# A graph layer kernel: the code for wide spans of targets moves from the main loops to a flagged phase at the end of each layer

## The chip, the cores and the metric

One NeuronCore of a Trainium2 chip runs the kernel. The time is that of one execution on the device in microseconds (us). The engines are named as in the profile: PE is TensorE's matmuls, PEld its weight loads, DVE VectorE, ACT ScalarE, POOL GpSimd, SP SyncE; a name with a q behind it (PEldq, DVEq) marks instructions that the engine's sequencer handles by itself, such as register loads, waits and branches.

## The reference

There are 12,500 nodes with 128 features and 200,000 edges with 64 features, sorted by target `dst`. The targets are drawn as 12500 u^2, so that low nodes have many edges and high nodes few. After a layer norm with relu, two message-passing layers follow, and the result is added to the input.

```
h = relu(layernorm(x))
for layer in (1, 2):
    msg = concat(h[src], edge_attr) @ W_msg.T        # 200000 x 192 -> 128
    agg = segment_sum(msg, dst, 12500)
    h   = gru(agg, h)                                # gates r, z, n from 6 products of 128 x 128
out = x + h
```

The kernel sums before it multiplies: it keeps `segment_sum(h[src])` and `segment_sum(edge_attr)` and applies `W_msg` to the sums.

## The kernel before

**Data.** `aggT` (128 features x nodes) and `edgeT` (64 x nodes) hold the sums in SBUF, with features on partitions. `hr` holds all node rows of the present layer. Small integer tables lie in row 64 of `edgeT`: `base_i` (each group's smallest target), `extra_i` (how many further windows a group needs), `npass_i` (how many further passes a block needs), `window_base` and `window_wide` (a block's smallest target, and whether its targets span more than a window), and `ready_i` (which chunks of nodes are complete after which step). They are made in the setup from `dst`, on VectorE with small matmuls that turn and spread them. From the setup VectorE goes on to the layer norm; the normalised rows are stored to `h_table` in DRAM, and the gathers read them from there.

**Two ways to sum.** The first 78 groups of 512 edges (`DENSE`, the nodes with many edges) are summed without a gather, in blocks of 24 tiles of 128 edges: one-hot matrices of source and target are multiplied to a small count matrix (`build_pack`, PE L607, copied by ScalarE at L1186), and that is multiplied with `hr` (`multiply`, PE L614). Each of 13 iterations of a layer does one block, in 8 slices spread over the iteration, and at the end a window matmul (`window_of_block`, L688) and an addition (`add_block`, L1028) bring it to `aggT`. The other 313 groups (the last with 320 edges) are gathered: GpSimd issues four indirect DMAs for each (`gather`, L532) into a ring of six slots `rows`, VectorE makes a one-hot matrix of the 80 targets from the group's smallest on (`onehot_of`, L938 and L941), TensorE multiplies (`group`, L657), and VectorE adds the 80 columns to `aggT` (`add_window`, L998 for the edge sums, L1001 for the row sums). A slot is free when TensorE's last matmul of its group has counted `group_summed`. In layer 0 the edge features are summed too (`attr_sums`, L640), for the dense groups in `attr_group`.

**Order.** All engines run a loop of 13 iterations, written out inside for 30 groups in layer 0 and 24 in layer 1. After every sixth gathered group and at the iteration's end each engine asks `ready_i` which chunks of 250 nodes are complete (`ready_chunks`, L338 to L341) and computes them (`chunk`: transposes L718 and L729, products of the sums L733 and L734, gates L737 to L746 on TensorE; activations and copies on ScalarE; L1082 to L1093 on VectorE). Every chunk's output is stored. Layer 1's gathers wait for all of layer 0's outputs. After the loop comes the last group of 320 edges (`TAIL`) and the chunks that are left (`last_chunks`).

**The unusual inputs.** A group whose targets span more than 80 nodes needs further windows, a tile of a block whose targets span more than 5 nodes needs the block again with shifted targets, and a block whose targets span more than one window of 128 is added tile by tile. Each place tests for this in the loop. TensorE and VectorE load `extra_i` for each group and branch (`extra_windows`: L620 and L621 on TensorE, L960 and L961 on VectorE). TensorE, VectorE and ScalarE load `npass_i` at each block's end and branch (`again`: L693 and L694, L1036 and L1037, L1203 and L1204). VectorE loads `window_wide` (L1021) and has two branches around the two ways to add a block (L1026 and L1029). `group` has the test behind its waits:

```
pe.wait_ge(rows_loaded[rr], rows_n * (16 * TILES) + 16 * TILES)
extra_windows(r, rr, g, parts, True)
for j in range(TILES):
    mm = nc.tensor.matmul(ps_win[r % 2][:, 0:WIN], rows[0:parts, rr, j, :], ...)
```

The loops' ends on TensorE and VectorE are L748 and L1104.

## Time and profile before

| | us |
|---|---|
| runs | 3688.25, 3702.47, 3693.58 |
| median | 3693.58 |
| the profiled execution | 3698.19 |
| its span | 3696.4 |

```profile
PEclk9887988887887887887876768777877877887887
...
## 3 DMA queue, kind: packets, MB, share of 16 engines
q0 software_dynamic: 80128, 164.07, 17.7%
...
q8 instruction: 360, 5.90, 0.7%
q14 instruction: 398, 3.26, 0.3%
```

### The profile page before, as it was taken

How to read it: one execution, taken by the hardware profiler on the slowest of the kernel's cores; microseconds unless marked ns; L12 is line 12 of the kernel's file. 1: busy time of each engine (PE TensorE's matmuls, PEld its weight loads, DVE VectorE, ACT ScalarE, POOL GpSimd, SP SyncE). 2: the span in 40 equal slices, each digit the busy share in tenths (PEclk: the TensorE clock that was granted, in tenths of full speed). 3: DMA queues.
4: the chain of work that ended last, by engine and by line, in shares of the span. 5: the costliest groups of instructions: out<-in, count | busy, mean ns of one | idle time of the engine just before them, and what ended most of it. 6: DMA issues, size and time to landing. Idle time of an engine off the chain costs nothing.

```text
span 3696.4 us, 82116 instructions
## 1 busy us (share of the span) xinstructions
PE 2875.1 (78%) x20436; PEld 2565.0 (69%) x20437; DVE 1493.4 (40%) x4420; ACT 1004.8 (27%) x2006; POOL 2479.5 (67%) x2528
## 2 busy tenths in 40 slices
PE   1887988898898888888876777777877787787786
PEld 1776877787787686777756667666766676676675
DVE  6444444444444443434332334333433443343342
ACT  5122222222232322232331222222322232232232
POOL 2777777776776675756607777777777766676661
PEclk9887988887887887887876768777877877887887
DMA  7333333333333232323315222222222222222221
GB/s 173 85 86 83 95 86 87 86 87 75 84 88 79 74 84 68 87 68 74 79 26 115 56 59 57 59 60 60 62 59 62 62 56 57 61 58 54 60 55 28
DMA packets 371230, 267.78 MB, mean 72 GB/s; under 512 B 240088, under 2 KB 330016, under 8 KB 370472
## 3 DMA queue, kind: packets, MB, share of 16 engines
q0 software_dynamic: 80128, 164.07, 17.7%
q1 hardware_dynamic: 266086, 71.80, 9.7%
q10 hardware_dynamic: 24258, 22.75, 2.2%
q8 instruction: 360, 5.90, 0.7%
q14 instruction: 398, 3.26, 0.3%
HBM read 239.14 MB, written 19.20 MB: 70 GB/s over the span
## 4 chain that ended last, share of the span: by engine, by line
PE 54%; issue 17%; DVE 7%; POOL 7%; DVEq 7%; ACT 4%; ACTq 2%; DMA 2%; POOLq 0%; SPq 0%
PE ps_v L614 16%; PE ps_win L657 13%; POOL rows L532 7%; PE ps_win L640 6%; PE ps_c L607 3%; PE ps_q L607 3%; DVEq L992 3%; PE ps_a L737 2%; DVEq L960 2%; PE ps_c L739 2%; PE ps_c L741 2%; ACTq L1223 1%; PE ps_b L742 1%; PE ps_d L744 1%; PE ps_d L746 1%
## 5 line engine op out<-in xcount | busy, mean ns | idle before, releaser
L532 POOL DMA_INDIRECT rows<-h_table,idx x1252 | 1229.5, 982 | 598.9 <-issue 394.8
L532 POOL DMA_INDIRECT rows<-x_table,idx x1252 | 1228.6, 981 | 522.0 <-issue 426.8
L657 PE MATMUL ps_win<-onehot,rows 128*128 128x80 f32 x5008 | 844.7, 321 | 295.4 <-issue 279.7
L657 PEld LDWEIGHTS ps_win<-onehot,rows 128*128 128x128 f32 x5008 | 745.7, 228 | 371.8 <-issue 359.6
L614 PE MATMUL ps_v<-hr,a_blk 125*120 125x128 f32 x5200 | 809.4, 328 | 0.0
L614 PEld LDWEIGHTS ps_v<-hr,a_blk 125*120 125x120 f32 x5200 | 789.5, 236 | 0.0
L1186 ACT COPY a_blk<-ps_q 125x390 f32<-125x390 f32 (+1 forms) x416 | 220.7, 530 | 1243.7 <-PE ps_q L607 1120.2
L927 DVE SCALAR_TENSOR_TENSOR v_hot<-v_cur,lane 128x390 bf16<-128x390 f32 (+1 forms) x834 | 422.7, 544 | 0.0
L640 PE MATMUL ps_win<-onehot,attr 128*64 128x80 f32 x3128 | 340.3, 264 | 104.2 <-issue 80.6
L1001 DVE TENSOR_TENSOR aggT<-aggT,ps_win 128x80 f32 x626 | 144.2, 230 | 661.3 <-PE ps_win L657 539.6
L640 PEld LDWEIGHTS ps_win<-onehot,attr 128*64 128x64 f32 x3128 | 280.4, 157 | 143.1 <-issue 99.8
L998 DVE TENSOR_TENSOR edgeT<-edgeT,ps_win 64x80 f32 x391 | 89.7, 229 | 710.6 <-PE ps_win L657 434.0
L941 DVE TENSOR_TENSOR onehot<-lane,rel 128x320 f32<-128x320 f32 x706 | 348.9, 494 | 25.9 <-DVE rel L938 1.9
L607 PE MATMUL ps_q<-v_hot,lo_hot 128*125 128x65 bf16 (+1 forms) x2496 | 234.8, 235 | 101.6 <-DVE v_hot L927 97.7
L607 PEld LDWEIGHTS ps_q<-v_hot,lo_hot 128*125 128x125 bf16 x2496 | 209.0, 156 | 118.3 <-DVE v_hot L927 114.9
L1186 ACT ACT_TABLE_LOAD x104 | 133.4, 1283 | 461.6 <-PE ps_q L607 446.0
L607 PE MATMUL ps_c<-v_hot,lo_hot 128*125 128x65 bf16 (+1 forms) x2496 | 247.3, 240 | 6.2 <-DVE v_hot L927 6.2
L1082 DVE SCALAR_TENSOR_TENSOR r_sb<-ps_a,bT,r_sb 128x250 f32<-128x250 f32 x100 | 47.8, 478 | 493.5 <-ACT r_sb L1253 291.2
L1186 ACT COPY a_blk<-ps_c 125x390 f32<-125x390 f32 (+1 forms) x416 | 220.0, 529 | 17.5 <-PE ps_c L607 12.2
L607 PEld LDWEIGHTS ps_c<-v_hot,lo_hot 128*125 128x125 bf16 x2496 | 210.3, 160 | 11.0 <-DVE v_hot L927 8.2
L718 PE MATMUL ps_d<-ident,m_sb 128*125 128x128 f32 x200 | 54.7, 361 | 170.4 <-issue 122.0
L938 DVE TENSOR_SCALAR rel<-dst_in,base_all 128x4 f32<-128x4 int32 x706 | 175.0, 248 | 4.2 <-DMA dst_in<-in_dst_dram 2.3
(161 smaller groups left out, 2027.3 us busy)
## 6 DMA issues: line engine op xcount, KB each, us to landing
attr<-in_edge_attr_dram SPq DMA_DIRECT2D x390, 128.0 KB
rows<-h_table,idx POOLq DMA_INDIRECT x1252
rows<-x_table,idx POOLq DMA_INDIRECT x1252
dst_in<-in_dst_dram SPq DMA_DIRECT2D x702, 2.0 KB
idx<-in_src_dram SPq DMA_DIRECT2D x624, 2.0 KB
x_table<-out_sb ACTq DMA_DIRECT2D x50, 125.0 KB
attr<-in_x_dram ACTq DMA_DIRECT2D x50, 125.0 KB
out_dram<-out_sb ACTq DMA_DIRECT2D x50, 125.0 KB
```

The costliest lines, as they stand in the source:

```text
L532: nc.gpsimd.indirect_dma_start(out=rows[0:parts, s, j, :], out_offset=None, in_=table[:, :], in_offset=bass.IndirectOffsetOnAxis(ap=idx[0: ...
L607: mm = nc.tensor.matmul((ps_q, ps_c)[k % 2][0:QUART, j * wide:(j + 1) * wide], lo_hot[:, k * PACK + j, :], v_hot[:, k % 2, j, 0:wide], sta ...
L614: mm = nc.tensor.matmul(ps_v[0:VC, 0:H], a_blk[:, t - slice_at[sl], :], hr[:, t, :], start=(t == 0), stop=(t == NT - 1))
L640: mm = nc.tensor.matmul(ps_win[r % 2][0:D, WIN:2 * WIN], attr[0:parts, r, j, :], onehot[0:parts, r % 2, j, :], start=(j == 0), stop=(j == ...
L657: mm = nc.tensor.matmul(ps_win[r % 2][:, 0:WIN], rows[0:parts, rr, j, :], onehot[0:parts, r % 2, j, :], start=(j == 0), stop=(j == TILES - 1))
L927: return nc.vector.scalar_tensor_tensor(out=v_hot[:, k % 2, :, 0:wide], in0=cur[:, k * PACK:(k + 1) * PACK].unsqueeze(2).to_broadcast([P, ...
L938: nc.vector.tensor_scalar(rel[:, s % 2, :], dst_in[:, s, :], float(N), base_all[:, bass.ds(g, 1)], ALU.min, ALU.subtract).then_inc(rel_rea ...
L941: nc.vector.tensor_tensor(onehot[:, s % 2, :, :], lane[:, 0:WIN].unsqueeze(1).to_broadcast([P, TILES, WIN]), rel[:, s % 2, :].unsqueeze(2) ...
L992: base = dve.value_load(base_i[0:1, bass.ds(g, 1)], min_val=0, max_val=N)
L998: ins = nc.vector.tensor_tensor(e, e, ps_win[s % 2][0:D, WIN:2 * WIN], ALU.add)
L1001: ins = nc.vector.tensor_tensor(a, a, ps_win[s % 2][:, 0:WIN], ALU.add)
L1186: return nc.scalar.copy(a_blk[:, 0:n, k * PACK * W:(k + 1) * PACK * W].rearrange("p h (j w) -> p j h w", w=W), (ps_q, ps_c)[k % 2][0:QUART ...
```

## The change

The tests leave the loops. A flag `over_i` is made in the setup: it is 1 if any group spans more than 80 nodes, or any block has a tile wider than 5 or is wider than a window. Where a block is unusual, its targets in the window matmul are moved out of reach (`vrel` plus 1000), so that its ordinary addition adds nothing, and `npass_i` counts its passes from 1. At the end of each layer, after the last group and ahead of the last chunks, each engine loads the flag once and branches over one phase (`overflow`), which loads the unusual groups again from DRAM, gathers them, adds their further windows, and repeats the unusual blocks. With the flag set, all chunks wait until the end of the layer (`over_need`). `add_block` loses its branches. For the flag the setup gets `tm_b` (the tiles' passes spread over 120 columns and so partitions), `spans`, and small steps behind them; the table `ready_i` is now asked of TensorE after these and not before. VectorE waits for its last window addition ahead of its flag test.

The diff, without the phase's own body for VectorE and ScalarE (the code of `extra_windows` and `again`, moved with new buffers):

```diff
+        def over_groups(eng, n_done, group):
+            def one(g, parts, sent):
+                n = eng.value_load(extra_i[0:1, bass.ds(g, 1)], min_val=0, max_val=N)
+                with eng.If(n > 0):
+                    group(g, parts, sent, n, eng.snap(n_done, min_val=0, max_val=1 << 16))
+                    eng.reg_add(n_done, n_done, 1)
+            with eng.Fori(0, DENSE) as g:
+                one(g, P, False)
+            with eng.Fori(DENSE, FULL) as g:
+                one(g, P, True)
+            one(FULL, REST, True)
...
+        def overflow(eng, body):
+            any_over = eng.value_load(over_i[0:1, 0:1], min_val=0, max_val=1)
+            with eng.If(any_over > 0):
+                body()
...
@@ SyncE
+                sp.wait_ge(over_done, done + 1)
+                sp.dma_start(dst_in[0:parts, 0, :], edges(dst, g, parts)).then_inc(over_dst, 16)
...
                     sp.dma_start(dst_in[0:REST, r, :], edges(dst, FULL, REST)).then_inc(dst_loaded[r], 16)
+                overflow(sp, lambda: over_body(layer))
...
@@ GpSimd
                 gather(0, 0, REST)
...
+                overflow(pool, lambda: over_groups(pool, over_count, over_gather))
@@ TensorE
-                mm = nc.tensor.matmul(ps_v[0:1, at], tm[:, k:k + 1], turn, start=True, stop=True)
+                mm = nc.tensor.matmul(ps_v[0:VC, at], tm_b[:, k, :], turn, start=True, stop=True)
...
                     pe.wait_ge(rows_loaded[rr], rows_n * (16 * TILES) + 16 * TILES)
-                    extra_windows(r, rr, g, parts, True)
...
                     hot_wait(p)
-                    extra_windows(r, None, g, P, False)
...
+                def over_body():
+                    pe.wait_ge(acc_free, (layer + 1) * ITERS + 1)
+                    pe.wait_ge(window_added, ORDERED[0] + layer * ORDERED[1] + 1)
+                    over_groups(pe, over_count, over_group)
+                    over_blocks(pe, over_block)
+                    pe.wait_ge(over_restored, layer + 1)
...
                             window_of_block(blk)
-                            again(it, blk)
...
+                group(TAIL[layer], 0, 0, REST, ITERS * (SUBS + 1), gather_use(layer, ITERS, 0))
+                overflow(pe, over_body)
                 last_chunks(pe, ...)
@@ VectorE, setup
+            nc.vector.tensor_copy(tm_b, tm[:, :].unsqueeze(2).to_broadcast([TROWS, TCOLS, VC]))
...
-            chained(nc.vector.tensor_tensor(max_all[0:1, :], max_all[0:1, :], base_all[0:1, :], ALU.subtract))
+            chained(nc.vector.tensor_tensor(spans[:, :], max_all[:, :], base_all[:, :], ALU.subtract))
+            nc.vector.tensor_reduce(over[:, 0:1], spans[0:VC, :], AX.X, ALU.max)
...
+            chained(nc.vector.tensor_scalar(over[:, 0:1], over[:, 0:1], WIN - 0.5, None, ALU.is_ge))
...
-            nc.vector.tensor_scalar(bend[:, :], bend[:, :], need[:, 0:1], None, ALU.is_ge).then_inc(need_ready, 1)
...
-            nc.vector.tensor_copy(window_wide, v_max[0:1, :])
-            own = v_work[:, 0:1, 0:ITERS].rearrange("p o b -> p (o b)")
-            chained(nc.vector.tensor_scalar(own, vrel[:, :], -1.0, own_row[:, 0:1], ALU.mult, ALU.add))
-            chained(nc.vector.tensor_tensor(own, own, v_max[:, :], ALU.mult))
-            nc.vector.tensor_tensor(vrel[:, :], vrel[:, :], own, ALU.add)
+            nc.vector.tensor_scalar(v_bad[:, :], v_pass[:, :], 0.5, None, ALU.is_ge)
+            chained(nc.vector.tensor_tensor(v_bad[:, :], v_bad[:, :], v_max[:, :], ALU.max))
+            nc.vector.scalar_tensor_tensor(out=v_pass[:, :], in0=v_pass[:, :], scalar=1.0, in1=v_bad[:, :],
+                                           op0=ALU.add, op1=ALU.mult)
+            nc.vector.scalar_tensor_tensor(out=vrel[:, :], in0=v_bad[:, :], scalar=OFF, in1=vrel[:, :],
+                                           op0=ALU.mult, op1=ALU.add)
+            chained(nc.vector.tensor_reduce(over[:, 1:2], v_bad[:, :], AX.X, ALU.max))
+            nc.vector.tensor_copy(npass_i, v_pass[0:1, :])
+            chained(nc.vector.tensor_tensor(over[:, 0:1], over[:, 0:1], over[:, 1:2], ALU.max))
+            nc.vector.tensor_copy(over_i, over[0:1, 0:1])
+            chained(nc.vector.tensor_scalar(over_need[:, :], over[:, 0:1], float(STEPS + 1), None, ALU.mult))
+            chained(nc.vector.tensor_tensor(need[0:VC, :], need[0:VC, :], over_need[:, :], ALU.max))
+            nc.vector.tensor_scalar(bend[0:VC, :], bend[0:VC, :], need[0:VC, 0:1], None, ALU.is_ge).then_inc(need_ready, 1)
             dve.wait_ge(ready_ps_ready, 1)
@@ VectorE, loops
                     base = dve.value_load(base_i[0:1, bass.ds(g, 1)], min_val=0, max_val=N)
-                    extra_windows(p, s, g, parts, base, sent)
                     added_before(p)
...
-                    wide = dve.value_load(window_wide[0:1, bass.ds(it, 1)], min_val=0, max_val=1)
                     at = dve.value_load(window_base[0:1, bass.ds(it, 1)], min_val=0, max_val=N)
                     added_before(place(layer, it, len(order(layer))))
                     dve.wait_ge(v_summed, blk + 1)
-                    dve.sem_inc(block_seen, 1)
-                    with dve.If(wide < 1):
-                        a = aggT[:, bass.ds(at, XWIN)]
-                        nc.vector.tensor_tensor(a, a, ps_v[:, 256:256 + XWIN], ALU.add).then_inc(acc_free, 1)
-                    with dve.If(wide > 0):
-                        add_tiles(tile_base, it * BT).then_inc(acc_free, 1)
+                    a = aggT[:, bass.ds(at, XWIN)]
+                    nc.vector.tensor_tensor(a, a, ps_v[:, 256:256 + XWIN], ALU.add).then_inc(acc_free, 1)
...
                             add_block(it, blk)
-                            again(it, blk)
...
                 add_window(TAIL[layer], FULL, 0, REST, True)
+                added_before(TAIL[layer] + 1)
+                overflow(dve, over_body)
                 last_chunks(dve, chunk)
@@ ScalarE
                             keep_acc().then_inc(v_kept, 1)
-                            again(it, blk)
...
+                overflow(act, lambda: over_blocks(act, over_block))
                 last_chunks(act, chunk)
```

## Rows read from the trace of the kernel before

**Rows 1.** The page: busy time, share of the span and instructions of each engine.
```profile
PE 2875.1 (78%) x20436; PEld 2565.0 (69%) x20437; DVE 1493.4 (40%) x4420; ACT 1004.8 (27%) x2006; POOL 2479.5 (67%) x2528
```

**Rows 2.** By line, GpSimd, five stretches: count | busy, mean ns | idle before.
```profile
L532 POOL DMA_INDIRECT rows<-h_table,idx x480 | 469.3, 978 | 187.7 <-issue 177.7 <-PE ps_win L657 9.4 <-PE ps_win L640 0.6
L532 POOL DMA_INDIRECT rows<-h_table,idx x288 | 284.1, 986 | 116.3 <-issue 82.8 <-PE ps_win L657 27.3 <-DMA idx<-in_src_dram 6.2
L532 POOL DMA_INDIRECT rows<-h_table,idx x484 | 476.1, 984 | 294.8 <-issue 134.2 <-PE ps_win L657 117.8 <-DMA idx<-in_src_dram 42.8
L532 POOL DMA_INDIRECT rows<-x_table,idx x768 | 752.1, 979 | 300.1 <-issue 287.0 <-PE ps_win L657 13.1
L532 POOL DMA_INDIRECT rows<-x_table,idx x485 | 477.5, 984 | 222.2 <-issue 140.2 <-PE ps_win L657 82.0
```

**Rows 3.** Timeline, setup and first gather.
```profile
28.11 0.56 DVE L834 TENSOR_REDUCE aggT<-aggT 128x1 f32<-128x392 f32 x1
...
86.65 1.14 POOL L532 DMA_INDIRECT rows<-h_table,idx  x1 [39.63 <-issue]
```

**Rows 4.** The waits by total, GpSimd: total us, times, longest.
```profile
POOL rows L532 <- issue: 821.6, 2357, 61.7
```

**Rows 5.** By source line, the group test: duration ns min/median/max, first and last start.
```profile
L620 PEldq TENSOR_LOAD <-edgeT x704: 297/302/494, 94.5 to 3655.4; - x176
L621 PEldq COMPARE_BRANCH  x704: 208/218/383, 95.4 to 3656.0; - x176
```

**Rows 6.** By source line, the block test, the loop's end and the load behind.
```profile
L694 PEldq COMPARE_BRANCH  x26: 3410/3836/4335, 219.3 to 3641.0; - x26
...
L748 PEldq COMPARE_BRANCH  x26: 73/3628/4205, 225.4 to 3655.2; - x26
...
L1036 DVEq SEQ_ASSERT  x26: 23/23/23, 224.9 to 3644.2; - x26
...
L338 DVEq TENSOR_LOAD <-edgeT x104: 300/305/1056, 123.6 to 3647.2; - x104
```

**Rows 7.** Timeline, 1416 to 1424: start, duration us, instruction, idle before.
```profile
1419.13 0.39 ACT L1243 COPY h_rows<-hr 125x256 f32 x1
...
1420.64 0.29 DVE L1028 TENSOR_TENSOR aggT<-aggT,ps_v 128x128 f32 x1 [1.29 <-issue]
...
1422.39 0.76 PE L718 MATMUL ps_d<-ident,m_sb 128*125 128x128 f32 x2 [5.93 <-issue]
...
1423.36 1.05 PE L733 MATMUL ps_b<-aggT,wT 128*128 x2
```

**Rows 8.** Waits of TensorE, 1291 to 1440 (total, times, longest); last row from the timeline.
```profile
PE ps_win L640 <- issue: 5.8, 4, 3.8
...
PE ps_q L607 <- DVE v_hot L927: 3.7, 3, 1.4
PE ps_win L657 <- issue: 2.8, 8, 0.8
...
PE ps_win L640 <- DVE onehot L941: 1.8, 1, 1.8
...
1224.06 0.23 DVE L998 TENSOR_TENSOR edgeT<-edgeT,ps_win 64x80 f32 x1 [1.99 <-issue]
```

**Rows 9.** Waits of TensorE, 3231 to 3369.
```profile
PE ps_win L657 <- issue: 11.3, 13, 3.5
...
PE ps_q L607 <- DVE v_hot L927: 5.7, 4, 1.8
```

**Rows 10.** Windows, two chunks: busy by engine, granted clock, DMA.
```profile
1203.50:1209.50 6.00, 5.41 (x27) 3.68 (x25) 1.43 (x4) 1.79 (x5) 4.48 (x6) 1.00 0.25 69
1891.50:1898.50 7.00, 7.00 (x20) 4.74 (x18) 0.83 (x2) 1.58 (x4) 0.00 (x0) 0.56 0.07 21
```

**Rows 11.** Timeline, end of layer 0.
```profile
1899.15 1.12 PE L657 MATMUL ps_win<-onehot,rows 80*128 80x80 f32 x8
...
1903.51 0.68 PE L733 MATMUL ps_b<-aggT,wT 128*128 x2 [1.12 <-DVE aggT L1001]
```

More of the change, by code:

```diff
@@ L554, in _, with over_gather @@
                 gather(0, 0, REST)
+                def over_gather(g, parts, sent, n, done):
+                    pool.wait_ge(over_idx, done * 16 + 16)
+                    pool.sem_inc(gather_issued, 1)
+                    for j in range(TILES):
+                        nc.gpsimd.indirect_dma_start(
+                            out=rows[0:parts, 0, j, :], out_offset=None, in_=table[:, :],
+                            in_offset=bass.IndirectOffsetOnAxis(ap=idx[0:parts, 0, 0, j:j + 1].bitcast(U32), axis=0),
+                        ).then_inc(over_rows, 16)
+                overflow(pool, lambda: over_groups(pool, over_count, over_gather))
         @block.tensor
@@ L599, in _ @@
             pe.reg_mov(extra_count, 0)
+            over_count = pe.alloc_register("pe_over_count")
+            pe.reg_mov(over_count, 0)
             again_count = pe.alloc_register("pe_again_count")
@@ new lines, in over_group @@
+                def over_group(g, parts, sent, n, done):
+                    pe.wait_ge(over_attr, done * 16 + 16)
+                    pe.wait_ge(over_rows, done * (16 * TILES) + 16 * TILES)
+                    pe.sem_inc(over_seen, 1)
+                    with pe.Fori(0, n):
+                        pe.reg_add(extra_count, extra_count, 1)
+                        count = pe.snap(extra_count, min_val=1, max_val=1 << 20)
+                        pe.wait_ge(x_onehot_ready, count)
+                        for j in range(TILES):
+                            nc.tensor.matmul(ps_win[0][:, XAT:XAT + XWIN], rows[0:parts, 0, j, :],
+                                             onehot_x[0:parts, j, :], start=(j == 0), stop=(j == TILES - 1))
+                        for j in range(TILES):
+                            mx = nc.tensor.matmul(ps_win[0][0:D, XAT + XWIN:XAT + 2 * XWIN], attr[0:parts, 1, j, :],
+                                                  onehot_x[0:parts, j, :], start=(j == 0), stop=(j == TILES - 1))
+                        mx.then_inc(x_summed, 1)
+                        pe.wait_ge(x_added, count)
@@ L645, in hot_wait, with group @@
                     pe.wait_ge(onehot_ready, p + (layer * (ORDERED[0] + 1) + 1))
-                def group(p, g, r, rr, parts, attr_n, rows_n):
+                def group(p, r, rr, parts, attr_n, rows_n):
                     if layer == 0:
@@ L752, in _ @@
                         if gi is None:
-                            attr_group(place(layer, it, q), it * RING + ai, q % RING, attr_n)
+                            attr_group(place(layer, it, q), q % RING, attr_n)
                         else:
-                            group(place(layer, it, q), gathered(it, gi), q % RING, gi % RING, P,
+                            group(place(layer, it, q), q % RING, gi % RING, P,
                                   attr_n, gather_use(layer, it, gi))
@@ new lines, in over_group @@
+                def over_group(g, parts, sent, n, done):
+                    base = dve.value_load(base_i[0:1, bass.ds(g, 1)], min_val=0, max_val=N)
+                    dve.wait_ge(over_dst, done * 16 + 16)
+                    nc.vector.tensor_scalar(rel_x[0:parts, :], dst_in[0:parts, 0, :], float(N), base_all[0:parts, bass.ds(g, 1)],
+                                            ALU.min, ALU.subtract).then_inc(rel_x_ready, 1)
+                    dve.drain()
+                    nc.vector.tensor_scalar(rel_x[0:parts, :], rel_x[0:parts, :], float(WIN), None, ALU.subtract)
+                    with dve.Fori(0, n) as k:
+                        dve.reg_add(extra_count, extra_count, 1)
+                        count = dve.snap(extra_count, min_val=1, max_val=1 << 20)
+                        dve.drain()
+                        nc.vector.tensor_tensor(
+                            onehot_x[0:parts, :, :],
+                            lane[0:parts, :].unsqueeze(1).to_broadcast([parts, TILES, XWIN]),
+                            rel_x[0:parts, :].unsqueeze(2).to_broadcast([parts, TILES, XWIN]),
+                            ALU.is_equal).then_inc(x_onehot_ready, 1)
+                        dve.wait_ge(x_summed, count)
+                        nc.vector.tensor_scalar(rel_x[0:parts, :], rel_x[0:parts, :], float(XWIN), None,
+                                                ALU.subtract)
+                        at = base + k * XWIN + WIN
+                        at = nc.s_assert_within(
+                            at, WIN, COLS - XWIN,
+                            skip_runtime_bounds_check_because="an extra window starts at or before the group's greatest node")
+                        ins = None
+                        if layer == 0:
+                            e = edgeT[0:D, bass.ds(at, XWIN)]
+                            ins = nc.vector.tensor_tensor(e, e, ps_win[0][0:D, XAT + XWIN:XAT + 2 * XWIN], ALU.add)
+                        if sent:
+                            a = aggT[:, bass.ds(at, XWIN)]
+                            ins = nc.vector.tensor_tensor(a, a, ps_win[0][:, XAT:XAT + XWIN], ALU.add)
+                        if ins is None:
+                            ins = nc.vector.tensor_copy(off_a[0:1, 0:1], ones[0:1, :])
+                        ins.then_inc(x_added, 1)
+                        dve.wait_ge(x_added, count)
+                        dve.sem_inc(block_seen, 1)
+                    dve.sem_inc(over_done, 1)
@@ L1066, in add_nodes, with over_body @@
+                def over_body():
+                    over_groups(dve, over_count, over_group)
+                    over_blocks(dve, over_block)
+                    for k in range(2):
+                        lo_pack(ITERS, k)
+                        ins = v_pack(v_cur, 0, k)
+                    ins.then_inc(over_restored, 1)
                 def add_nodes(cc):
```

213 lines of the change are left out of this document (92 added, 121 removed).

## The prediction

> **What bounds the kernel now.** I read the page first. PE, the weight loads and POOL are all busy, none near 100% [rows 1], so busy shares don't name the bound. The second view was GpSimd's instructions grouped by line, in five stretches. A group of edges needs four gathers; one takes 0.98 us, and the idle time before one is 0.30 to 0.31 us (0.305 taken) where nothing is late. The pace is 1.285 us a gather: 123 us for the 96 gathers of a loop iteration, 1609 us for the 1252 of a layer, 3218 us of the span for both. What idle time exceeds 0.305 us a gather is a stall, GpSimd waiting for a free ring slot, so for TensorE [rows 2]:
> - layer 0, iterations 0 to 4: 187.7 - 39.3 (before the first gather [rows 3]) - 480 x 0.305 = 2 us
> - iterations 5 to 7: 116.3 - 288 x 0.305 = 28 us
> - iterations 8 to 12: 294.8 - 484 x 0.305 = 147 us, of which 22 are the wait of the last gather, beside TensorE's work
> - layer 1, iterations 0 to 7: 300.1 - 61.4 (the wait for layer 0's output, 61.7 [rows 4] less 0.3) - 768 x 0.305 = 4 to 5 us
> - iterations 8 to 12: 222.2 - 485 x 0.305 = 74 us
>
> So early iterations run at GpSimd's pace and time saved elsewhere in them is worth nothing. In eight iterations of layer 0 and five of layer 1 TensorE's chain sets the end, through blocks, windows and node chunks that grow more frequent. Some 200 us of stalls are all that the loops can give; shorter waits in these 13 iterations count nearly in full.
>
> The third view was the sequencer's own instructions at the lines to be removed. No window matmul of the unusual path ran: all 704 tests per engine skip. On TensorE the test per group is a register load of 0.30 us and a branch of 0.22; VectorE's is a load of the same kind and a branch, with the register steps between them some 0.75 us [rows 5]. The test per block is another matter. Its branch jumps over the whole repeated block and takes 3.84 us each of 26 times. VectorE's branch at the same place shows little, but the load after it starts 3647.2 when the test's last record was at 3644.2: 3.0 us, less some 0.1 for the branch [rows 6]. The same size of stall stands at TensorE's loop-back, 3.63 us in the median [rows 6], which stays.
>
> **The change part by part.**
>
> *The block test leaves the loop.* TensorE ends the block's window matmul and stands idle for 5.93 us until it begins the chunk at 1422.39 [rows 7]. Load and branch are 0.5 + 3.84, with small parts 4.6. But two others then come last. ScalarE's copy of the chunk's rows (1419.13 + 0.39) moves up by its own test, 0.7 us as the other engines' loads [rows 5, 6] with what is around them, to 1418.8. VectorE's block addition (1420.64) loses the wide load and two branches, about 0.95, and stands at 1419.7 to 1420.0. TensorE's first aggregate matmul needs it: 1420.0 in place of 1423.36 to 1423.57 [rows 7]. Saved: 3.4 us in layer 0. In layer 1 the chain goes by VectorE's output addition, which loses 0.6 + 3.0: 3.6 us. Where GpSimd paces, it is nothing.
>
> *The group test leaves the loop.* In a saturated iteration of layer 0 the waits of TensorE [rows 8] are the small ones before row matmuls (2.8 us, 8 times), of which I give it 2.2; before edge matmuls 5.8, less the 3.8 of the loop-back, of which 1.6; and four on VectorE's one-hots (3.7 + 1.8), each with one test of 0.75 us in its chain, 3.0 in all. An example: after a chunk VectorE is idle 1.99 us before its window addition at 1224.06, for two register loads, one of them removed, and TensorE waits for the one-hot behind it [rows 8]. With the block's 3.4 this is 10.2. In layer 1 no edge matmuls cover the load: 11.3 us before row matmuls, less 3.5 of loop-back, is 7.8, of which 6.5 go; four one-hot waits 3.0; block 3.6: 13.1 [rows 9]. A shortened wait uncovers another, so I take eight tenths of both: 8.2 and 10.5 us an iteration (bounds: the block's part alone, 3.4 and 3.6; all of it and the clock's part below, 12.8 and 15.7).
>
> Sum of the loops: layer 0: 2 + 3 x 8.2 + 5 x 8.2 = 68. Layer 1: 4.5 + 5 x 10.5 = 57, less 3, for two of the five lie just over 123 us and have no more than 10 and 9 to give: 54. Together 122.
>
> *Clock.* [...] I take nothing.
>
> *The flag test at each layer's end* is new: a register load and a branch over a body as long as that which left, so the 0.5 + 3.84 of [rows 6] again on TensorE, and VectorE's, ScalarE's and SyncE's beside it. TensorE ends the last group's matmuls at 1900.27 and comes to the next chunk's aggregate matmul at 1903.51 [rows 11]. Issued from about 1899.3 on, the test ends 1903.6, the next load and test 1904.4, and the aggregate matmul, behind two pairs of transposes, starts about 1906: 2.5 us late. VectorE, queued behind its own test with the added wait for its last window addition, is needed only for the chunk's first gate, after five more pairs of matmuls. SyncE's next transfers are queued behind its test, but layer 1's gathers wait for stored rows; GpSimd's test hides there too. Twice 2.5 is 5 (bounds 0 and 10).
>
> *Setup.* VectorE goes from it straight into the layer norm, which leads to the first gather at 86.65 [rows 3]. Added: a copy of 360 columns and a reduction of 392 (each as the reduction [rows 3], 0.56), net seven small ones, which I put at 0.2 each (1.4), and a trip to TensorE and back, put at 0.5, which before lay under other copies. 3.0 us (bounds 1.5 and 5). The memset behind it shrinks, under gathers.
>
> Main estimate: -122 + 5 + 3 = -114. The profiled execution took 3698.2 (span 3696.4 and 1.8), 4.6 over the median of 3693.6. 3584 on its scale, 3580 on the median's.
>
> [...]
>
> **Rivals.**
> 1. Only the block's part pays, for the group loads are issued ahead under matmuls, as only 8 of an iteration's 24 row groups having a gap suggests [rows 8]. 2 + 8 x 3.4 + 4.5 + 5 x 3.6 = 52, less 8: -44, 3650. Against it: 0.6 to 0.8 us gaps that recur at the same lines.
> 2. Everything pays, and the clock: layer 0 2 + 28 (capped) + 5 x 12.8, layer 1 4.5 + 19 (two capped) + 3 x 15.7: 165, less 8: -157, 3537.
> 3. Layer 1's loop, without edge matmuls and now without both bodies, is short enough for its loop-back to be as quick as a chunk's (0.07). TensorE's 3.6 in three uncapped iterations more: -11, 3569; in layer 0's eight as well, -40, 3540. [...] Against: VectorE stalls there too, and so far nothing shows where the limit is.
> 4. Slower: the stalls are no queue of TensorE's but the chunk's own chain through ScalarE and VectorE, so the loops give nothing. Then setup (3 to 5) and the two far jumps at the layers' ends (up to 5.2 each, where nothing covers them) remain: +8 to +15, 3701 to 3709. It decides if the iterations 8 to 12 keep their 74 and 125 us of stalls. Against it: TensorE is idle 5.93 us exactly at the test.
> 5. The flag comes out set: chunks move behind the loops, 25 a layer at about 10 us, +250 and more. Against it: in this trace no unusual code ran in any group or block, and the flag has the same conditions.
>
> **Chances.** Main estimate 0.50, first rival 0.19, second 0.17, third 0.08, fourth 0.05, fifth 0.01. A change of 0.5%, 18 us, can be told from none. Faster by more 0.93, within 0.04, slower 0.03. The range runs from just under the second rival, 3530, to just over the first, 3655; the main estimate's own is 3560 to 3605.
>
> **What would show it.** Right: stalls over 0.305 us a gather in layer 0's last five iterations fall from 125 to near 85, in layer 1's from 74 to near 25; TensorE's idle before the chunk after a block falls from 5.9 to under 2.5; the first gather moves from 86.6 to about 89.6; two branches near 3.8 us stand at the layers' ends in place of 26. Wrong: stalls unchanged, or gathers slower than 0.98 us, which would take back what TensorE gives.

## The result and the profile after

The changed kernel takes 3471.5 us (median of four, 3470.7 to 3472.4) against 3693.4 of the kernel before: ratio 0.940, interval 0.938 to 0.942. That is 222 us less, nearly twice the 114 forecast and outside the range of 3530 to 3655. No instruction of the moved phase ran at either layer end.

The two spans, 3696.4 and 3469.1 us, differ by 227.3. GpSimd's gathers, grouped by line over the last four of the five stretches of [rows 2] (iterations 5 to 7 and 8 to 12 of layer 0, then 0 to 7 and 8 to 12 of layer 1), now read:

```profile
L591 POOL DMA_INDIRECT rows<-h_table,idx x288 | 283.4, 984 | 87.8 <-issue 82.9 <-PE ps_win L726 4.3 <-PE ps_win L710 0.6
L591 POOL DMA_INDIRECT rows<-h_table,idx x484 | 476.3, 984 | 189.5 <-issue 136.5 <-PE ps_win L726 39.2 <-DMA idx<-in_src_dram 13.8
L591 POOL DMA_INDIRECT rows<-x_table,idx x768 | 748.1, 974 | 291.1 <-issue 288.4 <-PE ps_win L726 2.7
L591 POOL DMA_INDIRECT rows<-x_table,idx x484 | 470.8, 973 | 152.9 <-issue 145.1 <-PE ps_win L726 7.9
```

Read as the prediction read [rows 2], idle time less 0.305 us a gather: iterations 5 to 7 of layer 0 have no stall left (28 before), 8 to 12 have 42 (147 before; 12 and 22 of these are the wait of the last gather), and layer 1's last five have 5 (74 before). The gathers kept their 0.97 to 0.99 us. From its first to its last gather layer 0 gave 132 us, layer 1 83 (74 of it stalls, the rest a slightly quicker pace); the end behind the last gather gave 8, the border between the layers 4, and setup took 1 more. So the loops gave the difference, as forecast, but layer 0 gave twice its 68 and layer 1 half as much again as its 54.

How a saturated iteration changed is read from windows over iterations 8 to 11 of layer 0, cut at the ends of TensorE's loop-back branches (the branch from a loop's end to its start). The columns are the stretch and its length, busy us (and instructions) of PE, PEld, DVE, ACT and POOL, granted clock, DMA share and GB/s. The kernel before:

```profile
1144.90:1738.40 593.50, 502.21 (x3704) 441.11 (x3704) 245.57 (x730) 172.70 (x348) 377.49 (x384) 0.83 0.31 77
```

and after:

```profile
1097.80:1621.90 524.10, 475.80 (x3704) 414.80 (x3704) 239.64 (x728) 171.88 (x348) 385.42 (x392) 0.87 0.33 86
```

Both hold the same 3704 matmuls. One iteration went from 148.4 to 131.0 us. TensorE's idle time (length less busy) fell from 22.8 to 12.1 us, and its busy time, for the same work, from 125.6 to 118.9, beside a granted clock of 0.87 for 0.83. So 10.7 us come from waits and 6.6 from the clock: the clock's records in the traces have two levels, 1.00 and 0.50; 46.5 us of an iteration's busy time lay at 0.50 before and 32.4 after, and half of that difference is 7.0. (The gate products, two matmuls 250 wide each, start 0.42 us apart at 1.00, in e15 from 1479.87 on, and 0.83 apart at 0.50, in the kernel after from 1482.66 on.) Layer 1's iterations 9 to 11 (by the same view 138.0 to 124.5 us) lose 4.3 of idle time and 9.1 of busy time, and are capped by GpSimd's 123.

The block's part can be read where [rows 7] stood, in the timeline of TensorE after an iteration's window matmul (here iteration 10, kernel after):

```profile
1464.80 0.49 PE L756 MATMUL ps_v<-v_onehot,v_rows 120*128 120x128 f32 x2
1466.59 0.47 PE L790 MATMUL ps_d<-ident,m_sb 128*125 128x128 f32 x2 [1.30 <-issue]
```

1.30 us of idle time in place of 5.93. The far branches are in the rows of TensorE's sequencer by source line (min/median/max ns, first and last start), first the flag test, then the loop-back of layer 1 (the 73 ns is the last one, which isn't taken):

```profile
L372 PEldq COMPARE_BRANCH  x2: 3673/3750/3826, 1760.2 to 3427.1; - x2
...
L820 PEldq COMPARE_BRANCH  x13: 73/219/223, 1933.1 to 3426.2; - x13
```

Against [rows 6]: 26 far jumps of 3.84 have become two of 3.75, and the loop-back of layer 1 takes 0.22 us where it took 3.6. Layer 0's still stalls (3.52 in the median).

### The profile page after: what moved, and what is told of

Read it like the earlier page. It is cut to its first block, busy times and chain, and to the rows that moved or that the text cites. A ratio compares the mean times of both kernels' runs of the same rounds, so it can differ in the third digit from the quotient of the medians.

```text
span 3469.1 us, 74591 instructions
## 1 busy us (share of the span) xinstructions
PE 2744.7 (79%) x20436; PEld 2472.6 (71%) x20437; DVE 1480.1 (43%) x4429; ACT 1000.4 (29%) x2006; POOL 2474.1 (71%) x2529
## 4 chain that ended last, share of the span: by engine, by line
PE 37%; POOL 31%; issue 16%; DVE 5%; ACT 3%; DMA 3%; DVEq 3%; ACTq 2%; POOLq 1%; SPq 0%
POOL rows L591 31%; PE ps_v L686 11%; PE ps_win L726 8%; PE ps_win L710 4%; PE ps_a L809 2%; PE ps_c L679 2%; PE ps_q L679 2%; DVEq L1082 1%; DMA rows<-h_table,idx 1%; PE ps_c L811 1%; PE ps_c L813 1%; PE ps_b L814 1%; ACT hr L1256 1%; PE ps_d L816 1%; ACTq L1306 1%
## 5 line engine op out<-in xcount | busy, mean ns | idle before, releaser
L726 PE MATMUL ps_win<-onehot,rows 128*128 128x80 f32 x5008 | 792.6, 309 | 269.1 <-DMA rows<-x_table,idx 195.2
L726 PEld LDWEIGHTS ps_win<-onehot,rows 128*128 128x128 f32 x5008 | 707.2, 218 | 318.1 <-issue 182.3
L686 PE MATMUL ps_v<-hr,a_blk 125*120 125x128 f32 x5200 | 819.3, 331 | 0.0
L710 PE MATMUL ps_win<-onehot,attr 128*64 128x80 f32 x3128 | 317.2, 252 | 60.9 <-issue 42.7
L679 PE MATMUL ps_q<-v_hot,lo_hot 128*125 128x65 bf16 (+1 forms) x2496 | 224.0, 229 | 149.5 <-DVE v_hot L1011 146.7
L710 PEld LDWEIGHTS ps_win<-onehot,attr 128*64 128x64 f32 x3128 | 259.0, 148 | 96.3 <-issue 57.0
L679 PEld LDWEIGHTS ps_q<-v_hot,lo_hot 128*125 128x125 bf16 x2496 | 199.5, 150 | 164.0 <-DVE v_hot L1011 161.3
L679 PE MATMUL ps_c<-v_hot,lo_hot 128*125 128x65 bf16 (+1 forms) x2496 | 235.2, 234 | 7.1 <-DVE v_hot L1011 7.1
L679 PEld LDWEIGHTS ps_c<-v_hot,lo_hot 128*125 128x125 bf16 x2496 | 198.1, 152 | 12.5 <-DVE v_hot L1011 9.2
```

Of the source, the lines that this page charges most:

```text
L679: mm = nc.tensor.matmul((ps_q, ps_c)[k % 2][0:QUART, j * wide:(j + 1) * wide], lo_hot[:, k * PACK + j, :], v_hot[:, k % 2, j, 0:wide], sta ...
L686: mm = nc.tensor.matmul(ps_v[0:VC, 0:H], a_blk[:, t - slice_at[sl], :], hr[:, t, :], start=(t == 0), stop=(t == NT - 1))
L710: mm = nc.tensor.matmul(ps_win[r % 2][0:D, WIN:2 * WIN], attr[0:parts, r, j, :], onehot[0:parts, r % 2, j, :], start=(j == 0), stop=(j == ...
```

## The experiments

A difference "against the kernel after" is made of the ratios to the kernel before, measured beside each run, times 3693. Half an interval is 5 to 11 us. "Unused matmuls" or "fill" are matmuls whose result nobody reads.

**e1 and e2: one part each.** From the kernel before, e1 takes out the block part:

```diff
-                            again(it, blk)                       # TensorE, VectorE, ScalarE
-                    with dve.If(wide < 1): ...                   # and its load
+                    a = aggT[:, bass.ds(at, XWIN)]
+                    nc.vector.tensor_tensor(a, a, ps_v[:, 256:256 + XWIN], ALU.add).then_inc(acc_free, 1)
```

and e2 the group part:

```diff
-                    extra_windows(r, rr, g, parts, True)         # TensorE, two places
-                    extra_windows(p, s, g, parts, base, sent)    # VectorE
```

> The kernel before with the block part alone taken out of the loops (the test for repeated blocks and its body on TensorE, VectorE and ScalarE; the test for a wide block on VectorE), the group tests kept, no flag phase. Theory T (the change gains by the waits it takes off TensorE, and by the granted clock that rises where TensorE idles less): 3.4 to 3.6 us of idle time less in each of the 13 saturated iterations and as much again in busy time by the clock, 80 to 95 us in all: 3600 to 3615. Rival B (the block's far jump is nearly all of the 222 us): 3490 to 3520. Rival G (the group tests are nearly all of it): 3670 to 3690. The prediction's own price of this part was 44 to 52 us: 3640 to 3650.

> The kernel before with the group part alone taken out (the test of every group for extra windows and its body, on TensorE and VectorE), the block's tests kept. Theory T: 6.8 (layer 0) to 9.5 us (layer 1) of idle time less in a saturated iteration, and about two thirds of that again by the clock: 130 to 160 us, 3535 to 3565. Together with the block's part more than the 222 us, because both are capped by GpSimd's pace. Rival B: 3660 to 3690. Rival G: 3470 to 3500. Loop-back branches: in both of these kernels TensorE's loops stay longer than layer 1's of the kernel after, so all 24 taken ones should stay at 3.4 to 3.8 us.

e1: 3622.2, ratio 0.980 (0.977 to 0.983), -74 us. e2: 3517.2, ratio 0.952 (0.949 to 0.954), -179 us. Neither rival holds; the group part is over twice the block's. Theory T gave the block's part too much (80 to 95) and the group's too little (130 to 160). The two sum to 253, more than the 222 of both, as is to be expected where GpSimd's pace caps them. A third of e1's gain lies in iterations 5 to 7 of layer 0, whose stalls fell from 28 to 5 us; iterations 8 to 11 are only 2.1 us shorter each, for their busy time rose. In layer 1 iterations 9 to 11 are 3.8 shorter, near the 3.6 forecast.

**e3, e7 and e4: idle or busy behind the block.** In the kernel after, behind the block's window matmul:

```diff
+                    for _ in range(IDLE):     # e3: 14, e7: 7
+                        pe.value_load(npass_i[0:1, 0:1], min_val=0, max_val=N)
```
```diff
+                    for t in range(18):       # e4
+                        nc.tensor.matmul(ps_q[0:VC, 0:H], ident[0:QUART, 0:VC], hr[:, t, :], start=True, stop=True)
```

> The kernel after, with 14 register loads (0.30 us each, 4.2 us) on TensorE behind each block's window matmul: idle time of the length of the removed far jump, without the jump and without its body. Theory T: a saturated iteration of layer 0 loses 4.2 us and 2 to 3 more by a lower granted clock; four to eight such in layer 0 and one or two in layer 1 come under it: +30 to +50 us, 3500 to 3520. Rival N (the clock has nothing to do with the idle time; it rose for another reason): +15 to +25 us, and the same as the kernel with matmuls in that place.

> The kernel after, with 18 more matmuls of the size of the block products on TensorE (0.236 us each at a granted clock of 1.00, 4.25 us; their result is not used) at the same place: the same length as the 14 loads, but busy. Theory T: the clock is kept, so only the 4.25 us count, and less where the clock gained by it speeds the chunk behind: +10 to +22 us, 3482 to 3494, and at least 12 us below the kernel with the loads. Rival N: as the kernel with the loads, within 5 us.

> As e3_idle with 7 register loads in place of 14. Those 14 took 9.1 us (0.65 us each with their register steps) and not 4.2, so they were no match in length for the 18 matmuls of e4_busy (4.25 us). 7 take 4.55 us. Theory T: the clock behind the block falls again to about 0.65 (0.83 without them) and the time lies well over that with the matmuls (3465): 4.55 plus 2 to 3 us in each of some seven saturated iterations, 3500 to 3530. Rival N: within 5 us of e4_busy plus 1.

e3: 3575.2, ratio 0.968 (0.965 to 0.970), +103 against the kernel after; its loads took 9.1 us in place of 4.2, so it is no match for e4. e7, with 4.55 us of idle time, 3520.2, ratio 0.951 (0.950 to 0.953), +43. e4, with as long a stretch of matmuls, 3465.4, ratio 0.938 (0.935 to 0.940): -8, no slower than the kernel after although TensorE does 4.1 us more in every iteration. Idle time and work of the same length differ by 51 us. Theory T met e7's total, but e4 came out 17 us under its range, and the mechanism was another. In iterations 8 to 11 of layer 0 e7's 4.55 us made an iteration 3.2 us longer and e3's 9.1 made it 9.1 longer: the idle stretch cost at most its own length there and no 2 to 3 us more of clock. (In iterations 9 to 11 of layer 1 e7's busy time did rise, by 2.4 us an iteration.) The work in its place cost nothing, because it raised the clock: of its 4.1 us only 1.3 came on top of the busy time. The 10 us behind the block of iteration 10, in windows of e7 and of e4:

```profile
1482.90:1492.90 10.00, 7.88 (x20) 5.43 (x20) 1.68 (x4) 3.64 (x8) 7.56 (x9) 0.63 0.24 65
```
```profile
1471.50:1481.50 10.00, 6.94 (x26) 4.34 (x25) 2.15 (x5) 5.15 (x12) 7.56 (x9) 0.90 0.27 77
```

0.63 against 0.90, and 26 matmuls in place of 20. The same stretch of the kernel after has 0.66 already: 1.3 us of idle time, and two pauses of 0.55 and 0.54 in the chunk behind, stood ahead of the clock's fall to 0.50 at 1468.5. So e7's longer gap had little to lose there, and in e4 the clock stays at 1.00 until 1479.5. The timeline of e4 shows the fill with no gap on either side:

```profile
1466.05 0.49 PE L757 MATMUL ps_v<-v_onehot,v_rows 120*128 120x128 f32 x2
1466.38 4.10 PE L760 MATMUL ps_q<-hr,ident 125*120 125x128 f32 x36
1470.37 0.47 PE L793 MATMUL ps_d<-ident,m_sb 128*125 128x128 f32 x2
```

**e5, e9 and e10: the group test without its body.** In the kernel after, on both engines (e5), on TensorE alone (e9), on VectorE alone (e10), where the kernel before had it:

```diff
+                    t = eng.value_load(extra_i[0:1, bass.ds(g, 1)], min_val=0, max_val=N)
+                    with eng.If(t > 0):
+                        eng.reg_add(extra_count, extra_count, 1)
```

> The kernel after, with the test of each group put back on TensorE and VectorE (register load and branch at the same places as before), but over a body of one register addition in place of the matmuls. It separates the test from the length of the code and the instructions fetched for it. Theory T (the waits that the tests put on the path, and the granted clock behind them): nearly all of the group part comes back, 110 to 150 us, 3580 to 3620, as the kernel before without its block part (3622). Rival L (the code's length and its fetching made the loops slow): within 20 us of the kernel after, under 3490.

> e5_tests_short with the group test on TensorE alone. e5 lost 163 us by both engines' tests. The prediction's step gave TensorE's own loads 3.8 of 6.8 us an iteration in layer 0 and 6.5 of 9.5 in layer 1. If those shares hold: +95 to +115, 3565 to 3590. If the tests on VectorE (in the chain of the one-hots) are what counts: under 3520. If TensorE's are all: 3610 and more.

> e5_tests_short with the group test on VectorE alone. By the prediction's shares (3.0 us an iteration in both layers): +45 to +70, 3515 to 3540. If TensorE's are all that counts: under 3480. The loop-back on TensorE stays quick in layer 1, for its code has the same length as after.

e5: 3634.5, ratio 0.981 (0.979 to 0.983), +154 against the kernel after, a little over the 110 to 150 expected. It is as slow as e1 (ratio 0.980), which has the bodies too. So the length of the bodies and the fetching of their code are not what made the group part dear: the tests are. e9: 3517.2, ratio 0.953 (0.951 to 0.955), +49. e10: 3598.3, ratio 0.976 (0.973 to 0.978), +132. This is the other way round than the prediction's shares had it: VectorE's test is the dear one, TensorE's costs 1.2 us an iteration in layer 0. Windows over iterations 8 to 11 of layer 0, first e9, then e10:

```profile
1097.00:1625.90 528.90, 473.37 (x3704) 412.83 (x3704) 240.75 (x730) 171.52 (x348) 381.36 (x388) 0.88 0.33 85
```
```profile
1112.20:1690.50 578.30, 509.36 (x3704) 444.78 (x3704) 243.24 (x727) 171.88 (x348) 380.00 (x385) 0.82 0.30 78
```

e9's four iterations are 4.8 us longer than those of the kernel after, e10's 54.2. The waits of TensorE over the same stretch (total us, times, longest) say where it comes in. The kernel after:

```profile
PE ps_q L679 <- DVE v_hot L1011: 6.6, 9, 0.9
PE ps_win L710 <- DVE onehot L1025: 5.3, 4, 1.4
...
PE ps_b L805 <- DVE aggT L1114: 2.3, 4, 0.6
```

and e10:

```profile
PE ps_q L679 <- DVE v_hot L1011: 15.2, 10, 1.7
PE ps_win L710 <- DVE onehot L1025: 15.1, 14, 2.6
...
PE ps_b L805 <- DVE aggT L1117: 5.9, 4, 1.6
```

These waits on VectorE went from 14.2 to 36.2 us in four iterations, 5.5 more in each. TensorE's busy time rose by 8.4 more (509.36 less 475.80, over 4) at a clock of 0.82 for 0.87. That is the clock: 0.873 over 0.817 is 1.07, and so is the ratio of the busy times. VectorE itself is busy 42% of this stretch: it isn't full, it is late. Its load sits ahead of a window's addition, and the next one-hot, which TensorE then waits for, stands behind that addition.

The changes side by side, us per iteration, from such windows over iterations 8 to 11 of layer 0 (e1, e2 and e13 against the kernel before, the others against the kernel after). The last two columns are no differences: the busy time that lay at the level 0.50 by the clock's records, and how often in an iteration TensorE stood idle for over 1 us. They are 46.5 and 5.8 in the kernel before, 32.4 and 3.8 in the kernel after.

| kernel | idle | busy | length | busy at 0.50 | idle over 1 us |
|---|---|---|---|---|---|
| e1, block part out | -4.1 | +2.0 | -2.1 | 49.8 | 6.8 |
| e2, group part out | -6.7 | -5.4 | -12.1 | 36.3 | 3.8 |
| e13, fill beside the far jump | -4.3 | +2.6 (4.5 of fill) | -1.7 | 42.1 | 5.8 |
| e3, 9.1 of idle time behind the block | +8.3 | +0.9 | +9.1 | 35.7 | 3.8 |
| e7, 4.55 of idle time | +3.4 | -0.2 | +3.2 | 33.3 | 3.8 |
| e4, 4.1 of fill there | -2.0 | +1.3 (4.1 of fill) | -0.7 | 27.6 | 2.8 |
| e9, test on TensorE | +1.8 | -0.6 | +1.2 | 30.3 | 2.8 |
| e10, test on VectorE | +5.2 | +8.4 | +13.5 | 49.5 | 7.0 |
| e5, both | +6.4 | +9.2 | +15.6 | 50.6 | 6.8 |

In these iterations the clock doesn't go with the sum of the idle time: e3 has more of it than e10 and far less busy time at the lower level. The five kernels with VectorE's group test (before, e1, e13, e10, e5) have 42 to 51 us there, the others of the table and the kernel after 28 to 36. It goes with how often TensorE stands idle for over 1 us (the 1 us is a line drawn for this count). VectorE's test adds two or three such stretches (before against e2, e10 against the kernel after); e3 and e7 only lengthen one that was there, and TensorE's own test adds shorter ones.

In layer 1 (iterations 9 to 11) the picture is less plain: e9 has fewer stretches over 1 us than the kernel after (5.7 for 11.3) and yet 43.3 us at the lower level for 34.1. There TensorE's own test costs 5.0 us an iteration, and VectorE's 7.4. e9's layer-1 stalls are 31 us (5 after), layer 0's 52 (42 after). Part of that is that its longer loop stalls at the loop-back again (3.44 us in the median); that layer 1 has no edge matmuls to cover the test is a likely reason for the rest, and not shown.

**e6: without the flag phase.**

```diff
-                overflow(pe, over_body)        # and on SyncE, GpSimd, VectorE, ScalarE
```

> The kernel after without the flag test and its phase at the layers' ends, on all five engines (SyncE, GpSimd, TensorE, VectorE, ScalarE). The prediction put them at 2.5 us each, 5 in all (bounds 0 and 10): 3463 to 3469. If the rise of the border's clock matters more than that, under 3460; if both far jumps are hidden, 3471.

3469.9, ratio 0.938 (0.936 to 0.939): -8, where 5 were forecast. The two intervals overlap (the kernel after has 0.938 to 0.942), so this is no measure of the phase. The border between the layers took 50.6 us in place of 57.3.

**e8, e12 and e15: unused matmuls in more of the idle places.** e8 is e4 with this between two chunks in a row:

```diff
+                    with eng.If(i > low):
+                        between()              # 9 matmuls 128 wide; e12, e15: 2, 512 wide
                     chunk(i)
```

e12 uses 512-wide matmuls throughout and adds 4 ahead of layer 0's loop-back and 4 ahead of the flag test; e15 leaves the last ones out. e14 is the kernel after, unchanged, beside e15 on one chip.

> e4_busy with 9 more unused matmuls (0.236 us each, 2.1 us) on TensorE between two chunks that follow each other, where it idles 2.7 us for ScalarE and VectorE and the granted clock falls to 0.5 to 0.6 behind it. Theory T: the clock behind those gaps stays at 1.00; a saturated iteration of layer 0 has two or three of them, each worth about 2.5 us, capped by GpSimd's pace, and the chunks behind each layer's loop gain as well: 15 to 35 us below e4_busy, 3430 to 3450. Rival N: 0 to 10 us over e4_busy, since the matmuls fill a gap but delay what comes behind by a little.

> The kernel after with unused matmuls four times as wide (128x512, some 0.94 us each at a granted clock of 1.00), so that the loops grow by few instructions: 5 behind each block's window matmul, 2 between two chunks in a row, 4 ahead of the loop-back of layer 0 and 4 ahead of the flag test. Theory T: as e8_warm (3457), and the loop-back of layer 1 stays quick (its loop is hardly longer than e4_busy's, which was), and the far jumps run beside matmuls already issued, so that no drop of the clock stands behind them: 3435 to 3455. If a far jump starts only when the matmuls before it are done, the 4 ahead of it cost their 3.8 us and gain the clock behind: 3450 to 3470. Rival N: over 3480.

> The kernel after, unchanged, as the measure of e15 on the same chip: 3465 to 3475.

> e12_best without the 4 matmuls ahead of the flag test, which delayed layer 1's first gather by some 7 us against e8_warm (59.8 us after layer 0's last gather; 52.9 there). Theory T: 3445 to 3457, at least 12 us below e14. Rival: as e14.

e8: 3457.0, ratio 0.934 (0.933 to 0.936). e12: 3456.7, ratio 0.936 (0.934 to 0.938). e14: 3481.4, ratio 0.940 (0.939 to 0.942). e15: 3451.7, ratio 0.933 (0.932 to 0.935), 30 us under e14. It is the lowest ratio found, though e8's interval overlaps it, and beats both kernels by adding useless work. e8 and e12 came out over theory T's ranges (3430 to 3450, and 3435 to 3455), and e14 over its own (3465 to 3475) on a chip where the kernel before is slower too (3699.5). e15's window over iterations 8 to 11 of layer 0:

```profile
1101.10:1613.70 512.60, 481.36 (x3792) 407.43 (x3792) 241.38 (x728) 172.32 (x348) 380.18 (x389) 0.94 0.36 88
```

Idle time is 7.8 us an iteration and the clock 0.94, with 15.2 us of busy time at the lower level and 1.2 idle stretches over 1 us. An iteration is 128.2 us, 5 over GpSimd's pace: there is little left to win here. The gap at layer 0's loop-back (2.9 us in the kernel after) is under 0.7, although the branch there still takes 3.6 us: it runs beside the matmuls that are already issued.

**e11: a longer loop that does nothing more.** In layer 1's chunks, four copies of 60 instructions behind a register that is always zero:

```diff
+                        with pe.If(pe.snap(extra_count, min_val=0, max_val=1 << 20) > 0):
+                            for _ in range(60):
+                                pe.sem_inc(over_seen, 1)
```

> The kernel after with TensorE's loop of layer 1 made longer by 4 times 60 instructions that never run (behind a branch on a register, inside the chunk's code). Theory S (a loop-back stalls or not by the loop's length; rival three of the prediction): the 12 loop-backs of layer 1 take 3.6 to 3.8 us again in place of 0.22, and the time rises by no more than 3.6 us in each of three to five iterations plus the clock behind it: +5 to +25, 3476 to 3496. Rival: the loop-backs became quick because the far jump over the repeated block left, whatever the length: they stay at 0.22 us and the time stays within 3 us of the kernel after.

3479.0, ratio 0.942 (0.940 to 0.944): +9, within the expected 5 to 25, though the intervals touch. The branch rows of layer 1, in e11:

```profile
L824 PEldq COMPARE_BRANCH  x13: 73/3562/3982, 1939.3 to 3437.5; - x13
```

The stall is back, so length decides and not the far jump that left the loop. In iterations 9 to 11 of layer 1 it made an iteration 1.4 us longer: the busy time rose by 3.6, and the idle time fell. The other kernels bound the length at which it comes: e4's loop is 72 instructions longer than the kernel after's (18 products of four records each) and its 12 loop-backs of layer 1 stay at 0.22; e8's is 144 longer than e4's by its four copies of nine, not counting the branches, and stalls at 3.70.

**e13: the kernel before, busy beside its far jump.** Nothing removed; 5 unused 512-wide matmuls behind the window matmul, ahead of `again`.

> The kernel before with nothing removed, and 5 unused matmuls (128x512, 0.94 us each at a granted clock of 1.00) on TensorE ahead of each block test: they run beside the far jump in which TensorE stood idle for 5.9 us. No wait gets shorter; only the granted clock behind the block (0.55 to 0.72 in the 10 us behind it) can change. Theory T: the chunk behind runs at 1.00 and is 2.6 us or more shorter in each of 13 saturated iterations, less what the matmuls delay: -25 to -60 us, 3635 to 3670. Rival N (the clock doesn't follow the idle time, or the time doesn't follow the clock): 3690 to 3700. Rival J (the far jump starts only when the matmuls are done): -35 + 13 x 4.7, over 3705.

3683.6, ratio 0.996 (0.994 to 0.998): -15 us, faster but under the expected 25 to 60. By the table, 1.7 us an iteration are gained for a fill that keeps TensorE busy 4.5: busy time rose by 2.6 only, so the clock gave back 1.9. The idle time behind the fill is still 2.2 us (5.9 before), and the idle stretches over 1 us are as many as before. Keeping busy at one place does little while many other waits remain. No run filled the other places of the kernel before, so how much of the 222 us could be had with the tests in place isn't shown.

## Why the prediction was wrong

The bound was read rightly. GpSimd's pace and TensorE's stalls over it hold for both kernels, nearly all of the loops' gain lay in the iterations named, and the cap stood where it was put. (Its "some 200 us" of stalls was loose: the stalls it lists, without the last gather's wait, are 233, and the loops gave 215.) These steps held:
- *Block test*: idle time before the chunk 5.9 to 1.3 (forecast under 2.5). Alone, without a flag phase, the part gave 74 us (e1) where rival one had 52.
- *Flag test*: two jumps of 3.75 us (3.84 forecast), 8 us with all five engines' parts (5 forecast, bounds 0 and 10), though that difference isn't clear of noise.

*Setup* cost less than the 3.0 put for it: the first gather starts at 87.59, 0.94 later than before. One pair of traces is a weak measure of this, for the kernels with the old setup have it at 85.3 to 86.7 (four traces) and those with the new at 87.2 to 88.5 (thirteen). The means are 1.7 us apart, just over the lower bound of 1.5. Two larger terms failed, the clock and VectorE's group test, and so did the factor on the sum, all in the same sense.

1. **"Clock. I take nothing."** This term was put at nothing, and it is the largest. Layer 0 gave 64 us more than forecast, and 39 of them are busy time that fell for the same matmuls: 6.6 in each of four iterations and 12.4 in the last. (The others: 12 by the discount of term 3, 3 in iterations 5 to 7, 10 in the wait of the last gather, 22.0 before and 11.9 after, which was counted as worth nothing.) The prediction looked for the clock at one place, behind the long idle stretch of the block [rows 10], and there the change gave little: the 10 us behind the block went from a clock of 0.62 to 0.66, for 1.3 us of idle time stayed, and e1, which takes out the block part alone, got no clock back (busy time +2.0). Only a fill gets it, 1.9 us an iteration in e13 and 2.8 in e4. What the change gave back lay with VectorE's group test: taking the group tests out gives 5.4 us of busy time back (e2), putting VectorE's in again costs 8.4 (e10), and putting TensorE's in again costs none in layer 0 (e9). Rival two, which took the clock once an iteration, was still 66 us too high. Its 12.8 and 15.7 are the 10.2 and 13.1 of the waits and 2.6 of clock, an estimate from [rows 10]: 7.0 us less the 4.4 that 20 matmuls take at the pace of 27 in 6.0 at 1.00. No run shows that shorter idle time ahead of the chunk gives these 2.6; the runs show none in e1, and the fills' 1.9 and 2.8 in their place.

2. **VectorE's group test at 3.0 us.** It was taken as one test of 0.75 us in each of four waits an iteration. On VectorE alone it opens waits that were covered: 28 in the rows of e10 above against 17, over four iterations. It cost 5.2 us of idle time and 8.4 of clock an iteration in layer 0. TensorE's own tests, put at 3.8 in layer 0, cost 1.8 of idle time there (13.9 in e9, 12.1 after). The two errors hid one another in the sum of idle time: that the full 10.2 forecast is near the 10.7 measured is luck.

3. **"A shortened wait uncovers another, so I take eight tenths."** No run shows such a loss: the idle time of layer 0 fell by about the unscaled sum, 2.5 us an iteration more than taken.

Of the rest, 18 us lie outside the loops (border and end gave 13 where 5 of loss were forecast), and 29 in layer 1. Nine of these are a slightly quicker pace of the gathers. In the rest idle time fell by 4.3 us an iteration and busy time by 9.1, where 10.5 of idle time and nothing of clock were put; how the cap shared them out can't be told.

Rival three came true in layer 1: the loop-back fell from 3.6 to 0.22 us. By e11 it is worth 9 us (about the 11 forecast). e11 changed hardly more than the distance between the loop's end and its start and got the stall back (3.56 us for 0.22).

That short waits can go with a lower clock is seen in e10 (0.87 to 0.82 in layer 0, with no pause over 3.0 us). In e9 it isn't: layer 0 has more pauses there than in the kernel after (49 over 0.3 us in iterations 8 to 11, for 32), all of the added ones under 1 us, and keeps 0.88.

What stays open: that idle stretches of 1 to 3 us cause the fall is inferred. In layer 0 their number goes with it over all the kernels, and e4 and e15, where filling gaps took some of them away, raised the clock; but no run filled the waits on VectorE alone, and in layer 1 the number doesn't go with the clock.

## What to carry to other kernels

Where TensorE sets the pace, don't stop at its longest wait: the waits of 1 to 3 us that recur in an iteration can cost more clock than idle time (8.4 and 5.2 us here), while one stretch made longer cost about its length. A register load on an engine that is 40% busy still sits in somebody's chain; ask who waits for what that engine makes next, and try the load and branch alone, on one engine at a time. Where a wait can't be removed, matmuls whose result nobody reads can be faster than idle time (e4 against e7, 51 us), and wide ones keep the loop short enough to branch back without a stall (layer 1's loop-back takes 0.22 us in e12 and e15, and 3.70 in e8 with narrow ones).

## What the hardware showed that was not expected

- 18 products that nobody reads (4.1 us an iteration) cost nothing (e4); with more such places the kernel after became 30 us faster.
- VectorE's one register load and branch per group, some 0.75 us on an engine that is busy 42%, cost 132 us (e10).
- 9.1 us of idle time in one place left 35.7 us of an iteration's busy time at the clock's level 0.50 (e3), and three more waits of over 1 us left 49.5 (e10); the kernel after has 32.4.
- TensorE's sequencer runs a far jump beside matmuls already issued: behind five wide ones the gap at the block test fell from 5.9 to 2.2 us (e13), behind four the gap at the loop-back from 2.9 to under 0.7 (e15).
- A loop-back of TensorE takes 0.22 us or over 3 us, and 144 instructions and four branches more are enough to pass from one to the other (e4 against e8).
- A register load with its register steps took 0.65 us on TensorE when repeated (14 in 9.1 us), not the 0.30 of the load alone.
